# Reordering the opening of a lookup-and-interaction kernel: table load, small ids on 128 partitions, early one-hots

## The chip, the cores and the metric

The kernel runs on one core of a Trainium2 chip. The metric is the device time of one execution in microseconds. The kernel before takes 517.38 us, the median of three runs (516.92 to 517.89).

## What is computed

A recommender model for 2048 tokens. For each token, 26 ids look up rows of 32 floats in 26 tables (1000 to 125000 rows each). Two layers of a compressed interaction network follow, then three dense layers:

```
e  = stack([tbl_f[ids[:, f]] for f in range(26)], axis=1)        # 2048 x 26 x 32
x1 = einsum('bik,bjk,hij->bhk', e, e, W1) + b1                   # h = 128
x2 = einsum('bik,bjk,hij->bhk', x1, e, W2) + b2
z  = sum(concat([x1, x2], axis=1), axis=-1)                      # 2048 x 256
h  = relu(concat([z, dense_ctx], axis=1) @ W_top1 + b_top1)      # 512
h  = relu(h @ W_top2 + b_top2)                                   # 256
y  = h @ W_top3                                                  # 2048 x 1
```

The kernel never forms x1. It sums products of two and of three fields over the 32 positions and multiplies the sums with weights that it derives from W1 and W2 at the start.

## The kernel before

**Tiles.** The tokens are worked in 16 tiles of 128, two tiles to a block. Tiles 0 and 1 are written out, tiles 2 to 13 run in a loop over blocks, 14 and 15 are written out again. For each tile:

- POOL gathers 20 large fields with 20 indirect DMAs (L394) into one of two `rows` buffers; the gathers of tile t wait until tile t - 2 has been transposed (L392).
- The six small tables (five of 1000 rows, one of 1250) stay in SBUF, split into three bf16 parts (`split_small`, L522). A small id is looked up with a matmul: ACT converts the ids of a tile to fp16 (`convert_ids`, L914), DVE compares them with row numbers into 18 one-hot tiles (`find_rows`, L561: 8 for the five tables, 10 for the sixth), PE multiplies the one-hots with the parts (`look_up`, L672: 40 matmuls for group 0, 10 for group 1), and DVE adds the three parts into `rows` (`add_parts`, L580).
- DVE transposes `rows` (L599) and builds, for each half of the tile, the diagonal operand (L617) and the products of pairs of fields (L618 to L627). That is `product_tile`, L589.
- PE makes triple sums from a half in four banks of 4 steps (`triple_banks`, L744); ACT copies them out (L982, L987); PE multiplies them with the first weights (`sum_triples`, L770), the second weights (`sum_cross`, `sum_pairs`) and runs the dense layers (`mlp_result`, L815) of the tile before, in an order written out in `tile` (L850).

**Opening.** PE multiplies W2 by the symmetrised W1 into 26 column sums (L706), four PSUM banks in turn; ACT copies each out (L936). `W2` comes in four parts, for columns 0, 4, 10 and 18 on. Tile 0's lookups go into `acc_first` and `acc_second` between columns 16 and 18 (`look_up_first`, L687). DVE then forms wide weights (`make_wide1`, L461, with the additions of L456), builds tile 0's products after the first part of them, and ends with `make_wide2` (L485). PE transposes the wide weights (L718, L728), ACT copies them (L941, L948), and tile 0 runs to its end before tile 1 starts (`first_tile`, L866; `second_tile`, L883).

**What sets the order.** Every engine runs its own list in program order, and semaphores tie the lists together; a wait holds back all that is listed behind it on that engine. SP issues all loads (L324 to L347) and, tile by tile, moves pieces of the triple sums between partitions. `ids_int` is one buffer: the small ids of tile k + 1 are loaded when tile k's have been converted (L346). Tile 0's ids are converted ahead of ACT's copy of column 4 (L933), tile 1's after the dense input's copies (L1039). One-hots of tile 0 lie in `trip1`, all others in `sums`, whose place is free when the wide weights are done (L648). On SP, the loads of tiles 1 to 3's ids stand behind the eight moves of `dense_w`, which wait for DVE's `split_top` (L341).

The small tables come in two loads onto 125 partitions, the small ids in one onto 125 partitions, the same row of 768 ids to each.

Of the kernel before, what the change touches and what calls it, by code (L numbers as in the profile page):

```python
# [106 lines left out]
def build(nc, dense_ctx, ids, tables, w_top1, w_top2, w1, w2, vectors, ids_small, rows8, rows10, out):  # L107
    ctx = ExitStack()
    with ctx:
# [30 lines left out]
        first_onehots = onehots_in(trip1[:, :, :].rearrange("p j n -> p (j n)"), 0)  # L140
        later_onehots = onehots_in(sums_flat, 0)
        small_parts = sb("small_parts", [SMALL_PARTS, SMALL_CHUNKS, SPLITS, EMB], BF16)
        ids_int = sb("ids_int", [SMALL_PARTS, NSMALL * P], mybir.dt.int32)
# [4 lines left out]
        small_rows = early[0:SMALL_PARTS, 0:SMALL_CHUNKS * EMB]  # L148
# [126 lines left out]
        LOOK_FIRST8, LOOK_FIRST10 = 16, 18  # L275
        IDS_FIRST = 4
# [37 lines left out]
        def _(sp):  # L314
            def load_ids(k):

                sp.dma_start(ids_int[:, :], ids_small[k:k + 1, :].broadcast_to([SMALL_PARTS, NSMALL * P])
                             ).then_inc(ids_int_loaded, 16)

            def load_w2(n):  # L320
# [18 lines left out]
            sp.dma_start(top2[:, :, :], w_top2.rearrange("(m p) n -> p m n", p=P)).then_inc(small_loaded, 16)  # L339

# [59 lines left out]
        def _(dve):  # L400
# [121 lines left out]
            def split_small():  # L522

                dve.wait_ge(small_rows_loaded, 32)
                left = small_rows.rearrange("p (x k) -> p x k", k=EMB)
# [63 lines left out]
            def product_tile(i, q, look=True):  # L589
# [14 lines left out]
                if look:  # L604
                    add_parts(i, q, 1, (q + 1) % 2, 0)
                for h in range(2):
                    if look and h == 1:
                        add_parts(i, q, 1, (q + 1) % 2, 1)
# [14 lines left out]
                    for d in range(NA):  # L623
# [7 lines left out]
                        ALU.mult).then_inc(half_ready, 1)  # L631

            split_small()
            dve.wait_ge(row_of_ready, 1)
            find_rows(0, 0, 0, 0, first_onehots)
# [473 lines left out]
```

## Time and profile before

| | |
|---|---|
| median of the runs | 517.38 us |
| the profiled execution | 516.62 us |
| its span | 514.7 us |
| PE busy | 471.6 us (92%) |
| DVE busy | 370.8 us (72%) |
| ACT busy | 197.8 us (38%) |
| POOL busy | 349.6 us (68%) |
| gathers on POOL | 320, mean 1090 ns |

The span runs from the first instruction to the last of one profiled execution, and all times below count from its start. Busy shares are means over the span; PE's includes the opening, in which it is often idle, and the long even stretch behind it. Matmuls are pipelined, so the ends of neighbours overlap in a timeline; in the chain of work each piece is counted once. In fp32 one matmul of the program appears as two instructions.

### The profile page before, as it was taken

The numbers are of one execution on the slowest core, as the hardware profiler recorded it, in microseconds if no ns is written. First come the engines' busy times: TensorE is split into PE (matmuls) and PEld (weight loads), VectorE is DVE, ScalarE is ACT, GpSimd is POOL, SyncE is SP. The second block draws the span as 40 slices with busy tenths as digits, with TensorE's granted clock in tenths as the row PEclk, the third lists the DMA queues.
The fourth block names the chain that finished last, engine by engine and source line by source line (L and its number), as shares of the span: only waits on it lengthen the run. The fifth ranks groups of instructions, "written<-read, shape, count | busy, mean of one in ns | idle before, by whom it ended". The sixth has DMA issues, their size and how long they took to land.

```text
span 514.7 us, 12771 instructions
## 1 busy us (share of the span) xinstructions
PE 471.6 (92%) x4720; PEld 449.2 (87%) x4720; DVE 370.8 (72%) x1228; ACT 197.8 (38%) x520; POOL 349.6 (68%) x328
## 2 busy tenths in 40 slices
PE   0894987893899999999999999999999999999997
PEld 0452976893899999999999999999999999999995
DVE  1789986949986868778786969686868686848000
ACT  4459433310333424252525252424242433433432
POOL 6877887777777777877777778777877777700000
PEclk9997899896999999999999999999999999999999
DMA  7612020211012120202020211112121212100000
GB/s 187 187 29 74 12 56 14 43 27 43 15 22 49 21 50 17 49 14 55 12 50 19 38 31 28 40 24 44 22 46 22 48 21 48 20 10 10 8 7 0
DMA packets 24341, 19.47 MB, mean 38 GB/s; under 512 B 8935, under 2 KB 21277, under 8 KB 24314
## 3 DMA queue, kind: packets, MB, share of 16 engines
q1 hardware_dynamic: 14074, 13.87, 8.6%
q0 software_dynamic: 10240, 5.26, 8.2%
q8 instruction: 14, 0.23, 0.2%
q14 instruction: 13, 0.11, 0.1%
HBM read 16.05 MB, written 0.01 MB: 31 GB/s over the span
## 4 chain that ended last, share of the span: by engine, by line
PE 83%; DVE 12%; DMA 2%; ACT 1%; issue 1%; SPq 1%; DVEq 0%
PE acc_first L754 21%; PE acc_z L780 18%; PE acc_second L763 15%; PE acc_look L681 6%; PE acc_mlp L840 5%; PE acc_z L789 4%; PE acc_mlp L831 3%; DVE late L456 3%; PE acc_mlp L832 3%; DVE diag L617 2%; DVE pairs L620 2%; DMA weights<-in_L_rec_W 2%; PE acc_mlp L706 2%; PE acc_mlp L846 2%; DVE pairs L627 1%; DVE pairs L624 1%
## 5 line engine op out<-in xcount | busy, mean ns | idle before, releaser
L394 POOL DMA_INDIRECT rows<-in_tbl,ids_all x320 | 348.7, 1090 | 99.3 <-issue 96.9
L754 PE MATMUL acc_first<-diag,pairs 128*127 128x108 f32 x1024 | 142.4, 284 | 15.2 <-DVE pairs L627 15.2
L754 PEld LDWEIGHTS acc_first<-diag,pairs 128*127 128x127 f32 x1024 | 128.0, 197 | 19.3 <-issue 9.5
L617 DVE COPY diag<-raw 32x416 f32<-32x416 f32 x128 | 71.7, 560 | 45.6 <-PE acc_second L763 42.2
L763 PE MATMUL acc_second<-diag,pairs 128*89 128x92 f32 x1024 | 104.5, 246 | 0.0
L982 ACT COPY trip<-acc_first 127x432 f32<-127x432 f32 x128 | 66.4, 518 | 92.8 <-PE acc_first L754 89.6
L780 PE MATMUL acc_z<-trip,weights 127*128 127x128 f32 x832 | 98.2, 276 | 1.0 <-ACT weights L941 1.0
L780 PEld LDWEIGHTS acc_z<-trip,weights 127*128 127x128 f32 x832 | 95.4, 192 | 1.1 <-ACT weights L941 1.1
L763 PEld LDWEIGHTS acc_second<-diag,pairs 128*89 128x89 f32 x1024 | 95.7, 162 | 0.0
L620 DVE TENSOR_TENSOR pairs<-raw 128x288 f32<-128x288 f32 (+8 forms) x288 | 71.3, 320 | 0.0
L584 DVE TENSOR_REDUCE rows<-acc_look 128x160 f32<-128x480 f32 (+1 forms) x30 | 13.6, 453 | 43.3 <-PE acc_look L681 42.9
L627 DVE TENSOR_TENSOR pairs<-raw 128x1152 f32<-128x1152 f32 x32 | 43.2, 1349 | 0.0
L987 ACT COPY trip<-acc_second 89x160 f32<-89x160 f32 x128 | 36.8, 288 | 16.1 <-PE acc_second L763 2.9
L681 PE MATMUL acc_look<-small_parts,sums 125*128 125x96 bf16 x750 | 36.8, 206 | 4.7 <-DVE rows L584 2.4
L624 DVE TENSOR_TENSOR pairs<-raw 128x128 f32<-128x128 f32 (+7 forms) x256 | 40.7, 235 | 0.0
L681 PEld LDWEIGHTS acc_look<-small_parts,sums 125*128 125x128 bf16 x750 | 34.5, 98 | 5.3 <-issue 5.1
L569 DVE TENSOR_SCALAR sums<-ids_half,row_of 125x640 bf16<-125x640 f16 x120 | 38.6, 392 | 0.0
L1015 ACT ACTIVATE late<-acc_mlp,vecs 128x128 f32<-128x128 f32 x32 | 11.8, 367 | 60.5 <-PE acc_mlp L840 60.5
L840 PE MATMUL acc_mlp<-late,top 128*128 128x128 f32 x256 | 34.1, 278 | 0.9 <-ACT late L1011 0.9
L840 PEld LDWEIGHTS acc_mlp<-late,top 128*128 128x128 f32 x256 | 31.0, 192 | 1.4 <-ACT late L1011 1.4
L1011 ACT ACTIVATE late<-acc_mlp,vecs 128x128 f32<-128x128 f32 x64 | 23.5, 368 | 22.5 <-PE acc_mlp L833 22.5
L599 DVE STREAM_TRANSPOSE raw<-rows 128x832 f32<-128x832 f32 x16 | 28.1, 1759 | 0.3
(95 smaller groups left out, 404.1 us busy)
## 6 DMA issues: line engine op xcount, KB each, us to landing
ids_int<-in_ids_small SPq DMA_DIRECT2D x17, 375.0 KB
rows<-in_tbl,ids_all POOLq DMA_INDIRECT x320
gram<-trip SPq DMA_DIRECT2D x112, 8.5 KB
trip<-trip SPq DMA_DIRECT2D x90, 18.0 KB
weights<-in_L_rec_W SPq DMA_DIRECT2D x2, 512.0 KB, 13.6
top<-in_W_top SPq DMA_DIRECT2D x2, 512.0 KB, 4.7
pairs<-in_rows SPq DMA_DIRECT2D x1, 625.0 KB
trip<-trip SPq DMA_DIRECT2D x32, 8.5 KB
```

What stands on the lines that cost most here:

```text
L394: nc.gpsimd.indirect_dma_start(out=rows[t % 2][:, EMB * f:EMB * (f + 1)], out_offset=None, in_=tables[f], in_offset=bass.IndirectOffsetOnA ...
L569: nc.vector.tensor_scalar(onehots[0][:, a].rearrange("p f n -> p (f n)"), ids_half[buf][:, 0:N8 * P], row_of[0:SMALL_PARTS, a:a + 1], None ...
L617: nc.vector.tensor_copy(diag[half % 2][lanes, :, 0:FIELDS, g], x[lanes]).then_inc(half_ready, 1)
L620: nc.vector.tensor_tensor(dst[:, :, OFF_BC[d]:OFF_BC[d] + 2 * (NB_ - d)].rearrange("p t (s l) -> p t s l", s=2), bc[:, :, :, 0:NB_ - d], b ...
L624: nc.vector.tensor_tensor(dst[:, :, OFF_A[d]:OFF_A[d] + NA - d], x[:, :, A0:B0 - d], x[:, :, A0 + d:B0], ALU.mult).then_inc(half_ready, 1)
L627: nc.vector.tensor_tensor(dst[:, :, FIRST:FIRST + CROSS].rearrange("p t (a b) -> p t a b", b=NB_), x[:, :, A0:B0].unsqueeze(3).broadcast_t ...
L681: ins = nc.tensor.matmul(acc_look[:, at:at + SPLITS * EMB], later_onehots[group][:, a, f, :], small_parts[:, first + per * f + a].rearrang ...
L754: ins = nc.tensor.matmul(acc_first[n % 2][0:FIRST, FIELDS1 * G * x:FIELDS1 * G * (x + 1)], pairs[half % 2][:, t, 0:FIRST], diag[half % 2][ ...
L763: ins = nc.tensor.matmul(acc_second[n % 2][0:SECOND, SECOND_FIELDS * G * x:SECOND_FIELDS * G * (x + 1)], pairs[half % 2][:, t, FIRST:COLS] ...
L780: nc.tensor.matmul(acc_z[:, cols], weights1[0:FIRST, j, :], trip1[0:FIRST, j, cols], start=(j == 0), stop=False)
L840: ins = nc.tensor.matmul(acc[:, cols], top2[:, k, P * m:P * (m + 1)], hid1[:, k, cols], start=(k == 0), stop=(k == RES1 - 1))
L982: nc.scalar.copy(trip1[0:FIRST, :, tokens].rearrange("p j (t g) -> p t j g", g=G), acc_first[n % 2][0:FIRST, 0:BANK_STEPS * FIELDS1 * G].r ...
```

## The change

The six small tables are laid out on the host as one array of 128 rows (125 rows of data and three of zeros) and loaded in one run. The small ids go onto 128 partitions; the conversions still read 125. Tile 0's ids are loaded ahead of W2 and the tables, converted ahead of ACT's first column copy, and its one-hots are made ahead of the split of the tables. The ids of tiles 1 and 2 are loaded behind the top weights and ahead of the moves of `dense_w`. Tile 1's are converted ahead of the copy of column 8; its one-hots go into a new place in `pairs[1]`, its lookups after column 20, beside tile 0's after column 15, in the second pair of accumulators. Tile 2's one-hots take the place of tile 1's behind `make_wide2`, and tile 1's products run with `late_look`, in which the additions come one step later. On PE the lookups of tiles 2 and 3 move ahead into the first and second tile. The loops are not changed. The core of the diff:

```diff
-        small_rows = early[0:SMALL_PARTS, 0:SMALL_CHUNKS * EMB]
+        small_rows = early[:, 0:SMALL_CHUNKS * EMB]
...
-        LOOK_FIRST8, LOOK_FIRST10 = 16, 18
-        IDS_FIRST = 4
+        LOOK_EARLY = (15, 20)
+        IDS_FIRST = 8
...
-                sp.dma_start(ids_int[:, :], ids_small[k:k + 1, :].broadcast_to([SMALL_PARTS, NSMALL * P])
+                sp.dma_start(ids_int[:, :], ids_small[k:k + 1, :].broadcast_to([P, NSMALL * P])
...
-            sp.dma_start(small_rows[:, 0:SMALL_BLOCKS8 * EMB].rearrange("p (f r) -> p f r", f=N8),
-                         rows8.rearrange("f (p a) k -> p f (a k)", a=PER8)).then_inc(small_rows_loaded, 16)
-            sp.dma_start(small_rows[:, SMALL_BLOCKS8 * EMB:SMALL_CHUNKS * EMB].rearrange("p (f r) -> p f r", f=N10),
-                         rows10.rearrange("f (p a) k -> p f (a k)", a=PER10)).then_inc(small_rows_loaded, 16)
+            load_ids(0)
             load_w2(0)
-            load_ids(0)
+            sp.dma_start(small_rows, rows_small).then_inc(small_rows_loaded, 16)
...
+            for k in (1, 2):
+
+                sp.wait_ge(ids_half_ready, k)
+                load_ids(k)
 
             sp.wait_ge(top_split, 2 * SPLITS - 1)
             for n, (_a, b) in enumerate(DENSE_PAIRS):
                 sp.dma_start(dense_w[DENSE * n:DENSE * (n + 1), :], top_parts[:, b, :]).then_inc(dense_w_loaded, 16)
-            for k in (1, 2, 3):
-
-                sp.wait_ge(ids_half_ready, k)
-                load_ids(k)
+
+            sp.wait_ge(ids_half_ready, 3)
+            load_ids(3)
...
-                if look:
+                if look and not late_look:
                     add_parts(i, q, 1, (q + 1) % 2, 0)
                 for h in range(2):
                     if look and h == 1:
-                        add_parts(i, q, 1, (q + 1) % 2, 1)
+                        add_parts(i, q, 1, (q + 1) % 2, int(not late_look))
...
+                if look and late_look:
+                    add_parts(i, q, 1, (q + 1) % 2, 1)
+
             dve.wait_ge(row_of_ready, 1)
             find_rows(0, 0, 0, 0, first_onehots)
+            split_small()
+            find_rows(0, 1, 0, 1, second_onehots)
             split_dense()
+            split_top()
+            for k in range(2):
+                for group in range(2):
+                    add_parts(0, k, 0, k, group, (acc_first, acc_second)[group][k])
             set_ones(0)
-            split_top()
-            for group in range(2):
-                add_parts(0, 0, 0, 0, group, (acc_first, acc_second)[group][0])
...
-            find_rows(0, 1, 0, 1)
-            for group in range(2):
-                add_parts(0, 1, 0, 1, group)
-            product_tile(0, 1, look=False)
-            find_rows(0, 2, 0, 0)
-            for group in range(2):
-                add_parts(0, 2, 0, 0, group)
+            product_tile(0, 1, late_look=True)
...
-                if j in (LOOK_FIRST8, LOOK_FIRST10):
-                    look_up_first(int(j == LOOK_FIRST10))
+                if j in LOOK_EARLY:
+                    look_up_early(LOOK_EARLY.index(j), 0)
+                    look_up_early(LOOK_EARLY.index(j), 1)
...
-                look_up(0, 1, 0, 0)
+                look_up(0, 2, 0, 0)
                 sum_cross(0, 0)
-                look_up(0, 1, 0, 1)
...
-                look_up(0, 2, 0, 0)
-                sum_triples(0, 1, 0, TRIPLES_FIRST)
-                look_up(0, 2, 0, 1)
-                sum_triples(0, 1, TRIPLES_FIRST, FIELDS)
-                look_up(0, 3, 0, 0)
+                    if n == LOOK8_AFTER:
+                        look_up(0, 2, 0, 1)
+                    if n == BANKS_PER_TILE - 2:
+                        look_up(0, 3, 0, 0)
+                sum_triples(0, 1, 0, FIELDS)
                 look_up(0, 3, 0, 1)
...
+            convert_ids(0, 0, 0)
             for j in range(FIELDS):
                 if j == IDS_FIRST:
-                    convert_ids(0, 0, 0)
+                    convert_ids(0, 1, 0)
...
-            convert_ids(0, 1, 0)
+            convert_ids(0, 2, 0)
             await_sums()
             for d in range(NB_):
                 own_weights(d)
             act.wait_ge(dense_w_loaded, 16 * STACK)
             for n in range(BANKS_PER_TILE):
                 copy_triples(0, n)
-            convert_ids(0, 2, 0)
+            convert_ids(0, 3, 0)
             first_weights_by_feature()
             second_weights_by_feature()
             copy_second_sum(0, 0)
             copy_first_sum(0, 0)
             for r in range(RESULTS):
                 copy_result(0, 0, r)
-            convert_ids(0, 3, 0)
+            convert_ids(0, 4, 0)
             for n in range(BANKS_PER_TILE):
                 copy_triples(0, BANKS_PER_TILE + n)
-            convert_ids(0, 4, 0)
```

`look_up_early(k, group)` takes the place of `look_up_first(group)`: the same matmuls, for tile k, into accumulator k, after a wait for the split of the tables.

## Rows read from the trace of the kernel before

**Rows 1.** Busy time by stretch: PE, PEld, DVE, ACT, POOL, PEclk, DMA share, GB/s

```profile
134.87:502.70 367.83, 367.83 (x3872) 361.65 (x3872) 265.57 (x843) 137.99 (x354) 245.18 (x229) 1.00 0.14 29
```

**Rows 2.** Chain of work: start, us, what

```profile
14.41 1.85 PE acc_z L706 x2
...
20.70 0.76 PE acc_z L706 x2
...
30.56 1.70 PE acc_first L694 x40
...
34.57 0.32 DVE sums L468
...
99.47 0.90 PE acc_first L754 x8
100.37 0.63 PE acc_second L763 x8
```

**Rows 3.** DMA view, 0 to 30 us; SP timeline; landing of L339

```profile
GB/s 0 0 69 345 305 110 115 122 137 173 305 143 306 238 244 265 284 305 271 202 123 128 123 126 143 138 120 108 62 69 82 363 381 389 235 22 22 0 22 10
...
8.68 12.54 SPq L336 DMA_DIRECT2D trip<-in_W_top  x1
...
DMA to landing us min/median/max: 5.2/5.2/5.2
```

**Rows 4.** DVE groups to 34.6 us; DVE and ACT timelines (start, us, instruction)

```profile
L530 DVE TENSOR_TENSOR pairs<-pairs,small_parts 125x1600 f32<-125x1600 f32 x2 | 3.6, 1825 | 0.1
L527 DVE CAST small_parts<-pairs 125x1600 bf16<-125x1600 f32 x3 | 3.0, 994 | 7.7 <-DMA pairs<-in_rows 7.7
L569 DVE TENSOR_SCALAR trip<-ids_half,row_of 125x640 bf16<-125x640 f16 x8 | 2.7, 406 | 1.9 <-ACT ids_half L920 1.9
...
L576 DVE TENSOR_SCALAR trip<-ids_half,row_of 125x128 bf16<-125x128 f16 x10 | 1.9, 316 | 0.0
...
26.60 0.60 DVE L540 CAST trip<-pairs 128x768 bf16<-128x768 f32 x1
...
32.54 0.66 DVE L584 TENSOR_REDUCE rows<-acc_first 128x160 f32<-128x480 f32 x1
...
21.30 0.83 ACT L920 CAST ids_half<-ids_int 125x768 f16<-125x768 int32 x1
```

**Rows 5.** PE timeline; in brackets the wait before

```profile
88.64 0.60 PE L846 MATMUL acc_mlp<-late,vecs 128*1 128x128 f32 x4 [0.46 <-ACT late L1015]
91.46 1.41 PE L754 MATMUL acc_first<-diag,pairs 128*127 128x108 f32 x8 [2.22 <-DVE pairs L627]
...
107.15 3.13 PE L780 MATMUL acc_z<-trip,weights 127*128 127x128 f32 x26
...
125.00 2.04 PE L754 MATMUL acc_first<-diag,pairs 128*127 128x108 f32 x8 [6.49 <-DVE pairs L627]
...
134.87 1.87 PE L681 MATMUL acc_look<-small_parts,sums 125*128 125x96 bf16 x40 [1.44 <-DVE sums L569]
```

**Rows 6.** Gathers of tiles 0 and 12 on POOL; tile 12's start on PE

```profile
17.91 2.58 POOL L394 DMA_INDIRECT rows<-in_tbl,ids_all  x1 [0.30 <-issue]
...
368.52 1.04 POOL L394 DMA_INDIRECT rows<-in_tbl,ids_all  x1 [0.30 <-issue]
...
399.06 1.13 PE L754 MATMUL acc_first<-diag,pairs 128*127 128x108 f32 x8
```

**Rows 7.** DVE timeline, tile 1

```profile
74.57 1.71 DVE L576 TENSOR_SCALAR sums<-ids_half,row_of 125x128 bf16<-125x128 f16 x10
...
82.01 1.77 DVE L599 STREAM_TRANSPOSE raw<-rows 128x832 f32<-128x832 f32 x1
...
90.06 1.34 DVE L627 TENSOR_TENSOR pairs<-raw 128x1152 f32<-128x1152 f32 x1
```

**Rows 8.** Busy time by stretch, columns as in rows 1

```profile
92.50:95.90 3.40, 3.40 (x22) 3.40 (x22) 3.34 (x12) 0.90 (x3) 2.49 (x4) 0.55 0.32 83
...
125.00:130.00 5.00, 5.00 (x27) 5.00 (x28) 4.88 (x17) 0.84 (x3) 3.78 (x5) 0.53 0.08 13
```

More of the change, by code:

```diff
@@ L104, with build @@
 VECTORS = 2 + (TOP1 + 2 * TOP2) // P
-def build(nc, dense_ctx, ids, tables, w_top1, w_top2, w1, w2, vectors, ids_small, rows8, rows10, out):
+def build(nc, dense_ctx, ids, tables, w_top1, w_top2, w1, w2, vectors, ids_small, rows_small, out):
     ctx = ExitStack()
@@ L140, in build @@
         first_onehots = onehots_in(trip1[:, :, :].rearrange("p j n -> p (j n)"), 0)
+        second_onehots = onehots_in(pairs[1].rearrange("p t c -> p (t c)"), 0)
         later_onehots = onehots_in(sums_flat, 0)
         small_parts = sb("small_parts", [SMALL_PARTS, SMALL_CHUNKS, SPLITS, EMB], BF16)
-        ids_int = sb("ids_int", [SMALL_PARTS, NSMALL * P], mybir.dt.int32)
+        ids_int = sb("ids_int", [P, NSMALL * P], mybir.dt.int32)
         ids_half = [sb(f"ids_half{i}", [SMALL_PARTS, NSMALL * P], F16) for i in range(2)]
         early = pairs[0].rearrange("p t c -> p (t c)")
-        small_rows = early[0:SMALL_PARTS, 0:SMALL_CHUNKS * EMB]
+        small_rows = early[:, 0:SMALL_CHUNKS * EMB]
         dense_rows = early[:, SMALL_CHUNKS * EMB:SMALL_CHUNKS * EMB + TILES * DENSE].rearrange(
@@ L522, in split_small @@
             def split_small():
-                dve.wait_ge(small_rows_loaded, 32)
-                left = small_rows.rearrange("p (x k) -> p x k", k=EMB)
+                dve.wait_ge(small_rows_loaded, 16)
+                left = small_rows[0:SMALL_PARTS].rearrange("p (x k) -> p x k", k=EMB)
                 for n in range(SPLITS):
@@ L587, in add_parts, with product_tile @@
                     mybir.AxisListType.X, ALU.add).then_inc(look_added, 1)
-            def product_tile(i, q, look=True):
+            def product_tile(i, q, look=True, late_look=False):
                 if look:
@@ L685, in look_up, with look_up_early @@
                 ins.then_inc(look_done, 1)
-            def look_up_first(group):
+            def look_up_early(k, group):
                 num, per, first = ((N8, PER8, 0), (N10, PER10, SMALL_BLOCKS8))[group]
-                pe.wait_ge(onehot_ready, PER8 if group == 0 else ONEHOTS)
+                pe.wait_ge(small_split, 2 * SPLITS - 1)
+                pe.wait_ge(onehot_ready, k * ONEHOTS + (PER8 if group == 0 else ONEHOTS))
                 for f in range(num):
@@ L694, in look_up_first @@
                         ins = nc.tensor.matmul(
-                            (acc_first, acc_second)[group][0][:, at:at + SPLITS * EMB],
-                            first_onehots[group][:, a, f, :],
+                            (acc_first, acc_second)[group][k][:, at:at + SPLITS * EMB],
+                            (first_onehots, second_onehots)[k][group][:, a, f, :],
                             small_parts[:, first + per * f + a].rearrange("p s k -> p (s k)"),
@@ L919, in convert_ids @@
                 wait_for(act, onehot_ready, through(i, q, ONEHOTS, ONEHOTS * (more - 1)))
-                nc.scalar.copy(ids_half[buf][:, :], ids_int[:, :]).then_inc(ids_half_ready, 1)
+                nc.scalar.copy(ids_half[buf][:, :], ids_int[0:SMALL_PARTS, :]).then_inc(ids_half_ready, 1)
             act.wait_ge(consts_ready, 2)
@@ L1093 @@
     laid["ids_small"] = _np.concatenate([small, _np.zeros_like(small[:1])])
-    laid["rows8"] = _np.stack([given[f"tbl_{f}"] for f in TABLES8])
-    laid["rows10"] = _np.stack([given[f"tbl_{f}"] for f in TABLES10])
+    small = _np.concatenate([given[f"tbl_{f}"].reshape(SMALL_PARTS, -1) for f in TABLES8 + TABLES10], axis=1)
+    laid["rows_small"] = _np.concatenate([small, _np.zeros_like(small[:P - SMALL_PARTS])])
     nc = _bacc.Bacc("TRN2", target_bir_lowering=False, num_devices=1)
     names = (["dense_ctx", "ids"] + [f"tbl_{n}" for n in range(FIELDS)]
-             + ["W_top1", "W_top2", "L0_rec_W1", "L0_rec_W2", "vectors", "ids_small", "rows8", "rows10"])
+             + ["W_top1", "W_top2", "L0_rec_W1", "L0_rec_W2", "vectors", "ids_small", "rows_small"])
     arrays, args = {}, []
```

1 line of the change is left out of this document (removed).

## Prediction

> **What bounds the kernel now.** First I read the busy time by stage. From 134.87 us to 502.70 us PE is busy for the whole stretch, at full granted clock; before that it is not, as the later parts show [rows 1]. So what the opening saves arrives at the end one for one, as long as nothing else limits the long stretch. The question is when PE can enter it.
>
> Second, the engines' timelines up to that point. PE's first column sum waits 14.41 us for a load of W2; the 40 lookup matmuls of tile 0 take 1.70 us in the chain, and DVE begins the wide adds at 34.57 [rows 2]. From there to the end of the second weights the order of work is not touched by the change. Tile 1 starts on PE at 91.46 after 2.22 us of waiting, tile 2 at 125.00 after 6.49, both for DVE, and at 134.87 PE waits once more, 1.44 us, for tile 4's one-hots [rows 5]. Those three places are what the reordering aims at.
>
> Third, the DMA view of the first 30 us, in slices of 0.75 us. From 15 to 21 us the DMA engines move about 125 GB/s with loads still outstanding; at 23 to 25 us they move 363 to 389. SP stands 12.54 us at L336, and the second top weights land 5.2 us after their issue [rows 3]. That is a third of the rate, as if most DMA engines had run out of work while a few still carried the loads on 125 partitions.
>
> Last, the gathers. POOL never waits for rows to come free in any amount worth naming; it simply issues 320 of them. Tile 12's last one ends at 368.52 + 1.04 = 369.56, and PE starts that tile at 399.06 [rows 6]. That distance of 29.5 us is the room for the whole gain, since an earlier PE does not move POOL.
>
> **The change, part by part.**
>
> *Loads.* Order now: ids, W1, vectors, tile 0's small ids, first W2 part, the tables in one load, the rest. SP had eleven loads out by 8.68 us [rows 3], so issuing sets no end. From W1's end at about 4.5 us, 384 + 256 + 800 + 384 + 512 + 512 KB = 2.9 MB lie ahead of dense_ctx. At 363 GB/s, the rate of the 128-row loads late in the opening [rows 3], that is 8.0 us, so SP leaves L336 near 12.5 instead of 21.2. The first W2 part lands near 6.5, and PE starts 8 us earlier. Bounds: at the 202 GB/s of the slower slices L336 ends near 19; at 389 GB/s near 12.
>
> *Tile 1's ids.* Their load is now queued behind the top weights, past L336: 12.5 + 0.5 + 5.2 us for the top weights + 393 KB at 363 GB/s, 1.1 us, gives 19.3. ACT converts them ahead of copy j = 8, in order, so the copies of banks 8 and later queue behind that wait, and PE behind its four banks, at j = 12. I take 20.0 for the landing, bounds 19 and 26 (the slower rate of above).
>
> *From there to the wide adds.* On PE: 0.83 us of conversion [rows 4] and one copy, 1.4 together; nine sums at 0.76 [rows 2] = 6.8; two lookups of 50 matmuls, 2.1 each (1.70 x 50/40) = 4.3; tail of the additions 0.7. Sum 13.2. On DVE, which by then has found tile 0's rows and split the tables (3.6 + 3.0 us), it is 0.9 + 4.6 for the second one-hots (2.7 + 1.9), 5.9 for both other splits (26.60 to 32.54) and 1.8 for two tiles' additions [rows 4]: also 13.2. So the wide adds start at 33.2 instead of 34.57: gain 1.3. The 8 us of earlier start are thus mostly spent on waiting for the second ids. Ends: 32 to 39, gain +2.5 to -4.5. PE's hole at j = 12 is covered by nothing.
>
> *Middle, at equal start of the wide adds.* PE ends tile 0's results at 88.64 + 0.60 = 89.2. DVE ends its one-hots at 74.57 + 1.71 = 76.3; they are tile 2's now, and tile 1's lookup, done early, no longer stands between. The transposition and first half follow, 90.06 + 1.34 - 82.01 = 9.4 us [rows 7], ready at 85.7. So PE starts tile 1 at 89.2, not 91.46. It runs 8 banks of 0.90 + 0.63 us, two thirds of the lookups, 2.1, sums of 2 x 3.1 less overlap, 6.0, a copy's wait 0.4, the last lookup 0.4 [rows 2, 5]: tile 2 can start at 110.4. DVE: second half to 93.5, tile 2's last lookup at 94.2 (after bank 2), one-hots of tile 3 4.3, transposition 1.9, lookup of tile 3 done at 102.0, addition 0.7, half 7.5: 110.2. So 110.4 takes the place of 125.00. From there to tile 4's first one-hots DVE needs what it needed, 9.9 us: 120.3 instead of 134.87. Gain 14.6. What is late next is this same wait: PE reaches it at 116.5 and stands some 4 us instead of 1.44.
>
> *Clock.* After waits of 2.22 and 6.49 us the granted clock fell (0.55 in the 3.40 us after the first, 0.53 in the 5.00 us after the second); after 1.44 it did not [rows 1, 5, 8]. A wait of 4 us is nearer to those that fell. The 3.4 us at half clock cost 1.7 us of PE work [rows 8]; I take 2.0, bounds 0 and 4 (the latter with a fall in the opening hole too).
>
> *Gathers.* Tile t's last gather must precede PE's start of tile t by: landing, 1.0 us allowed (no row shows it), transposition 1.9, two halves 15.0, additions 0.9, first one-hots 2.6, less the 6.0 us PE works before that lookup (three banks, and 12 cross sums at 3.13/26) = 15.4. Of 29.5 us that leaves 14.1. Nothing of the change moves the gathers: POOL works without holes. So the gain is capped near 14.1, give or take 1.5 for how POOL's long gathers fall.
>
> One group could move that cap. The gather at 17.91 took 2.58 us where 0.94 is usual [rows 6], beside both the crowded loads and DVE's table split. If the crowding did it, POOL regains some 3 us and the cap rises to 17. The Trainium skill, "SBUF — State Buffer", section "SBUF: two separate sides", says instead that a DVE operation in a two-port mode keeps POOL from writing descriptors; by that the split, still there, costs the gathers the same, and the cap stays. I leave it at 14.1.
>
> *Smaller edits.* The zero rows add 3 of 128 rows; the dense and top splits move behind no one who waits (their loads to dense_w are needed near 50 us, cover 12 us and more); set_ones is 0.1 us. Later small-id loads use all DMA engines and land sooner, with no one waiting. Cost nothing.
>
> **Sum.** 1.3 + 14.6 - 2.0 = 13.9, under a cap of 14.1. With two limits so near each other I take 13.5. The profiled execution took 516.62 us (514.7 of it span); the median is 517.38, 0.76 above. 517.4 - 13.5 = 503.9.
>
> **Rivals.**
> 1. *The second ids come late, or the clock falls in the opening hole.* The hole at j = 12 is 2 to 7 us long; for a fall there speak the falls after other holes [rows 8], against it that PE works right up to it. Wide adds at 36 to 39 and up to 2 us more of half clock: gain 6 to 11, time 506 to 511.
> 2. *The 128-row loads spread no better* (the change doesn't do what it says): ids and tables keep few DMA engines, L336 ends near 21, the second ids land near 27.8, the wide adds start near 41.0, 6.4 us late; 14.6 - 6.4 - 2.0 leaves 6.2: 511.2. Against it: the first slices, with loads of 128 rows, run at 345 GB/s [rows 3]. The Trainium skill, "DMA: Bandwidth & Descriptors", section "Why a DMA increments its semaphore by 16 and not by 1", lets a load use the largest number of engines up to 16 that divides its slowest dimension: 5 for 125, 16 for 128. By that rule this rival falls, and the third of the rate seen above agrees with 5/16; as no row shows the small ids on 128, I leave it 0.06.
> 3. *Gathers are quicker and the opening clean*: gain 16, time 501.4.
> 4. *Slower:* the wait for tile 1's ids ahead of copy j = 8 holds ACT, and through four full banks PE, past the point where the middle's 12.6 us are used up: landing after about 34 us. That would take an L336 stall ending near 27 instead of 12.5. At a landing of 37, 3 us later still, 520.4. Against it: 21.2 is the end with two crowded loads ahead.
> 5. *No change:* the same wait landing at 34.
>
> **How the numbers follow.** Forecast 0.55, rival 1 0.25, rival 2 0.06, rival 3 0.08, rival 4 0.04, rival 5 0.02. A measurement here can tell about 0.2%, 1 us, from no change. Faster 0.94, same 0.02, slower 0.04. The forecast's own range is 502 to 506; with most of rivals 1 and 3 the range is 501.3 to 509.0.
>
> **What would show it.** Right: PE's first sum near 6.5; second conversion near 20 and a PE hole of 2 to 3 us ahead of j = 12; wide adds at 32 to 35; tile 1 without a wait on DVE; tile 2 near 109; one wait of about 4 us for tile 4's one-hots, then PE busy to the end; transpositions of late tiles starting right after their gathers. Wrong: L336 still ending near 21; small waits of PE in each late tile, which would say that the gathers set the pace; a long stretch at low clock before 35 us.

## The result, and the profile after

The changed kernel takes 510.41 us, the median of four runs (509.34 to 510.93); the kernel before, in four runs beside it, 517.31 (516.92 to 517.89). The ratio is 0.9864, interval 0.9852 to 0.9876: faster by 6.9 us, where 13.5 were forecast, and above the range of 501.3 to 509.0. The span of the profiled execution fell from 514.7 to 507.6. (The ratios in this document leave out executions more than 1.5% above the quickest of their kernel, while medians and ranges hold all; without those the medians of e2, e4, e7 and e8 below are 508.3, 511.3, 517.0 and 511.4.)

First the loads. SP's timeline of the changed kernel (start, us, instruction), and the DMA view of its first 30 us in slices of 0.75 us:

```profile
6.62 7.75 SPq L334 DMA_DIRECT2D trip<-in_W_top  x1
...
15.40 6.50 SPq L318 DMA_DIRECT2D ids_int<-in_ids_small  x2
```

```profile
GB/s 0 0 62 301 351 247 192 120 237 331 400 412 397 416 436 396 352 204 102 14 90 44 415 384 386 399 292 21 1 22 225 240 98 4 22 0 22 19 3 22
```

Where rows 3 had 12.54 us of standing and some 125 GB/s, SP now stands 7.75 us and the loads of 128 rows move at 396 to 436 GB/s. Next, PE's and ACT's timelines (in brackets the wait before):

```profile
8.79 1.84 PE L706 MATMUL acc_z<-pair_w,weights 128*128 128x452 f32 x2 [8.79 <-DMA weights<-in_L_rec_W]
...
22.02 1.03 PE L706 MATMUL acc_z<-pair_w,weights 128*128 128x452 f32 x2 [1.17 <-ACT sums L937]
...
25.16 1.86 PE L694 MATMUL acc_first<-small_parts,trip 125*128 125x96 bf16 x40
```

```profile
20.70 0.83 ACT L920 CAST ids_half<-ids_int 125x768 f16<-125x768 int32 x1 [2.31 <-DMA ids_int<-in_ids_small]
```

The second conversion is at 20.70 and PE's hole ahead of column 12 is 1.17 us. Up to here the opening goes nearly as forecast. Then DVE's timeline:

```profile
19.01 0.99 DVE L528 CAST small_parts<-pairs 125x1600 bf16<-125x1600 f32 x1
27.16 2.74 DVE L570 TENSOR_SCALAR pairs<-ids_half,row_of 125x640 bf16<-125x640 f16 x8 [7.15 <-PE acc_first L694]
...
38.85 0.40 DVE L469 COPY sums<-pair_w 128x452 f32<-128x452 f32 x1
```

Here the expected gain went. Tile 1's ids are converted by 21.53, but its one-hots start at 27.16, and the bracket names not ACT but PE's lookups of tile 0: DVE waits for the end of the 40 matmuls that start at 25.16. The wide adds begin at 38.85, 4.3 us later than the 34.57 of rows 2.

The middle, on PE's timeline again, and the busy time by stretch (us, PE, PEld, DVE, ACT, POOL, granted clock, DMA share, GB/s):

```profile
93.81 1.13 PE L755 MATMUL acc_first<-diag,pairs 128*127 128x108 f32 x8
...
115.23 1.10 PE L755 MATMUL acc_first<-diag,pairs 128*127 128x108 f32 x8
...
125.47 3.38 PE L680 MATMUL acc_look<-small_parts,sums 125*128 125x96 bf16 x40 [4.10 <-DVE sums L570]
...
130.06 1.18 PE L755 MATMUL acc_first<-diag,pairs 128*127 128x108 f32 x8
```

```profile
125.47:130.00 4.53, 4.53 (x46) 4.53 (x47) 3.86 (x12) 0.00 (x0) 3.52 (x4) 0.50 0.10 15
...
137.32:498.00 360.68, 360.56 (x3769) 354.19 (x3768) 254.57 (x814) 134.03 (x346) 246.81 (x225) 1.00 0.14 30
```

The waits of 2.22 and 6.49 us of rows 5 are gone; one of 4.10 is left, and behind it the granted clock is 0.50, the lower level, so that the lookup takes 3.38 us instead of 1.87. The same products start at 137.32 in the kernel before:

```profile
137.32 0.92 PE L754 MATMUL acc_first<-diag,pairs 128*127 128x108 f32 x7
```

So 7.3 us are gained at this point, and 7.1 at the end of the span: from here to the end PE is full, as before, and tile follows tile at 27.0 us.

### The profile page after: what moved, and what is told of

Its sections match the earlier page's. It is cut to its first block, busy times and chain, and to the rows that moved or that the text cites. A ratio compares the mean times of both kernels' runs of the same rounds, so it can differ in the third digit from the quotient of the medians.

```text
span 507.6 us, 12773 instructions
## 1 busy us (share of the span) xinstructions
PE 469.2 (92%) x4720; PEld 447.0 (88%) x4720; DVE 369.4 (73%) x1228; ACT 197.5 (39%) x520; POOL 352.4 (69%) x328
## 4 chain that ended last, share of the span: by engine, by line
PE 83%; DVE 10%; SPq 3%; ACT 2%; DMA 1%; issue 1%; DVEq 0%; ACTq 0%
PE acc_first L755 21%; PE acc_z L781 18%; PE acc_second L764 15%; PE acc_look L680 6%; PE acc_mlp L841 6%; PE acc_z L790 4%; PE acc_mlp L832 3%; PE acc_mlp L833 3%; DVE late L457 3%; PE acc_mlp L847 2%; SPq L334 2%; DVE diag L618 1%; DVE pairs L621 1%; DMA ids_int<-in_ids_small 1%; PE acc_z L809 1%
## 5 line engine op out<-in xcount | busy, mean ns | idle before, releaser
L755 PE MATMUL acc_first<-diag,pairs 128*127 128x108 f32 x1024 | 139.7, 280 | 13.5 <-DVE pairs L628 13.5
L755 PEld LDWEIGHTS acc_first<-diag,pairs 128*127 128x127 f32 x1024 | 125.5, 193 | 17.4 <-DVE pairs L628 13.6
L764 PE MATMUL acc_second<-diag,pairs 128*89 128x92 f32 x1024 | 102.8, 244 | 0.0
L618 DVE COPY diag<-raw 32x416 f32<-32x416 f32 x128 | 70.2, 549 | 38.0 <-PE acc_second L764 34.5
L764 PEld LDWEIGHTS acc_second<-diag,pairs 128*89 128x89 f32 x1024 | 94.0, 159 | 0.0
L628 DVE TENSOR_TENSOR pairs<-raw 128x1152 f32<-128x1152 f32 x32 | 43.1, 1348 | 0.0
L988 ACT COPY trip<-acc_second 89x160 f32<-89x160 f32 x128 | 36.8, 288 | 14.5 <-PE acc_second L764 0.9
L600 DVE STREAM_TRANSPOSE raw<-rows 128x832 f32<-128x832 f32 x16 | 28.2, 1763 | 17.3 <-DMA rows<-in_tbl,ids_all 17.3
L625 DVE TENSOR_TENSOR pairs<-raw 128x128 f32<-128x128 f32 (+7 forms) x256 | 40.7, 233 | 0.0
L570 DVE TENSOR_SCALAR sums<-ids_half,row_of 125x640 bf16<-125x640 f16 x112 | 36.1, 393 | 0.1
```

The costliest lines, as they stand in the source:

```text
L618: nc.vector.tensor_copy(diag[half % 2][lanes, :, 0:FIELDS, g], x[lanes]).then_inc(half_ready, 1)
L625: nc.vector.tensor_tensor(dst[:, :, OFF_A[d]:OFF_A[d] + NA - d], x[:, :, A0:B0 - d], x[:, :, A0 + d:B0], ALU.mult).then_inc(half_ready, 1)
L628: nc.vector.tensor_tensor(dst[:, :, FIRST:FIRST + CROSS].rearrange("p t (a b) -> p t a b", b=NB_), x[:, :, A0:B0].unsqueeze(3).broadcast_t ...
L755: ins = nc.tensor.matmul(acc_first[n % 2][0:FIRST, FIELDS1 * G * x:FIELDS1 * G * (x + 1)], pairs[half % 2][:, t, 0:FIRST], diag[half % 2][ ...
L764: ins = nc.tensor.matmul(acc_second[n % 2][0:SECOND, SECOND_FIELDS * G * x:SECOND_FIELDS * G * (x + 1)], pairs[half % 2][:, t, FIRST:COLS] ...
L988: nc.scalar.copy(trip2[0:SECOND, :, tokens].rearrange("p j (t g) -> p t j g", g=G), acc_second[n % 2][0:SECOND, 0:BANK_STEPS * SECOND_FIEL ...
```

## Experiments

Theory A at the outset: the change loses 5.2 us to the wait that `find_rows` contains and keeps the rest. Theory B: the second ids or the clock in the opening lose it. Theory C: the gathers hold PE as soon as it comes earlier. "Tile 3" and "tile 15" below are PE's starts of these tiles in the profiled execution: 155.9 and 477.9 before, 148.8 and 470.8 after. Behind tile 15 every run has the same 36.8 us.

### The opening: e1, e2, e7

e1 lets the one-hots of tile 1, whose place `pairs[1]` nobody has read yet, start without the wait. e2 brings tile 1's ids forward. e7 has both edits.

```diff
-            def find_rows(i, q, more, buf, onehots=later_onehots):
+            def find_rows(i, q, more, buf, onehots=later_onehots, shared=True):
...
-                    if a == 0:
+                    if a == 0 and shared:
                         wait_for(dve, look_done, through(i, q, 2, 2 * more - 1))
...
-            find_rows(0, 1, 0, 1, second_onehots)
+            find_rows(0, 1, 0, 1, second_onehots, shared=False)
```

```diff
+            sp.wait_ge(ids_half_ready, 1)
+            load_ids(1)
             sp.dma_start(dense_rows, dense_ctx.rearrange("(n p) d -> p n d", p=P)).then_inc(dense_loaded, 16)
...
-            for k in (1, 2):
-                sp.wait_ge(ids_half_ready, k)
-                load_ids(k)
+            sp.wait_ge(ids_half_ready, 2)
+            load_ids(2)
```

> The changed kernel, with tile 1's early one-hots no longer waiting for a lookup to be done (their place in pairs[1] has no earlier reader). Theory A, this wait on PE's lookup of tile 0 cost the opening 5.2 us: one-hots of tile 1 start near 21.6 instead of 27.2, the wide adds near 33.7 instead of 38.9, time near 505.2. Theory B, the late second ids set the wide adds: start of the wide adds within 1 us of 38.9, time 509.5 to 510.5. Theory C, the gathers already set the pace of the late tiles: wide adds earlier, but time still 510.

> The changed kernel, with tile 1's ids loaded ahead of dense_ctx, so that ACT does not wait for them at column 8. Theory A: PE loses its hole of 1.2 us before column 12, its lookup of tile 0 ends 1.2 us earlier and everything after moves with it: wide adds at 37.7, time near 509.2. Theory B: the wide adds move to about 33, time near 505. Theory C: 510.

> The changed kernel without the wait of tile 1's one-hots and with tile 1's ids ahead of dense_ctx. Theory A: wide adds near 32.4, PE's wait for tile 4's one-hots unchanged at about 4 us; the opening would give 6.5 us more than the change, but the late tiles' room for gathers ends near 5 us: time 504 to 505.5.

DVE's timeline of e1:

```profile
21.37 2.56 DVE L570 TENSOR_SCALAR pairs<-ids_half,row_of 125x640 bf16<-125x640 f16 x8 [2.04 <-ACT ids_half L920]
...
34.55 0.66 DVE L585 TENSOR_REDUCE rows<-acc_first 128x160 f32<-128x480 f32 x1 [2.41 <-PE acc_first L694]
35.50 0.40 DVE L469 COPY sums<-pair_w 128x452 f32<-128x452 f32 x1
```

The one-hots start at 21.37, the wide adds at 35.50 in e1, 36.64 in e2 and 31.44 in e7, instead of 38.85. Tile 3 follows: 146.6, 147.9, 142.8. Yet the times are 513.74 us (507.37 to 514.36, ratio 0.9896, 0.9824 to 0.9968), 512.79 (506.74 to 522.2; 0.9826, 0.978 to 0.9872) and 518.72 (514.64 to 523.41; 1.0003, 0.9936 to 1.0069): e7, the earliest of the three at tile 3, is the last at the end. Theory A is right about the opening, and the end is set elsewhere. In e1 the intervals from tile to tile are 27.0 us from tile 3 up to tile 10 and then 27.4, 31.3, 28.5 and 27.2. So theory A's times for e1 (505.2) and e7 (504 to 505.5) were missed.

### The two halves alone: e3, e6

e3 is the kernel before with the new loads and their order only (tables in one load on 128 rows, small ids on 128 partitions and ahead of W2). e6 is the changed kernel with the loads of before; its edit is shown, e3 makes the reverse one in the kernel before.

```diff
-                sp.dma_start(ids_int[:, :], ids_small[k:k + 1, :].broadcast_to([P, NSMALL * P])
+                sp.dma_start(ids_int[:, :], ids_small[k:k + 1, :].broadcast_to([SMALL_PARTS, NSMALL * P])
...
-            load_ids(0)
+            sp.dma_start(small_rows[:, 0:SMALL_BLOCKS8 * EMB].rearrange("p (f r) -> p f r", f=N8),
+                         rows8.rearrange("f (p a) k -> p f (a k)", a=PER8)).then_inc(small_rows_loaded, 16)
...
             load_w2(0)
-            sp.dma_start(small_rows, rows_small).then_inc(small_rows_loaded, 16)
+            load_ids(0)
```

> The kernel before, with only the loads of the change: tables in one run and small ids on 128 partitions, tile 0's ids first. Nothing of the order on PE, DVE and ACT is touched. Theory A: PE starts at 8.8, the wide adds near 29 instead of 34.6, time near 511.7, that is the loads alone give most of what the whole change gave. If the loads only shift idle time, the wide adds stay within 1 us of 34.6 and the time at 517.

> The changed kernel with the old loads: tables in two runs and small ids on 125 partitions, tables ahead of the ids. Theory A: the second ids land near 29, ACT and PE stand at columns 8 and 12 for them, the lookup of tile 0 ends near 36, the one-hots of tile 1 wait for that, wide adds near 48, which eats the gain of the middle: time 518 to 520, slower than before. If the order were worth its 13 us of the middle whatever the loads, time near 508.

e3: 516.47 us (512.37 to 525.7), ratio 0.9967 (0.9928 to 1.0007), no difference that can be told; its wide adds start at 28.48, 6.0 us earlier, tile 3 at 151.9 and tile 15 at 473.9, 4.0 earlier. Nothing holds PE late in its profiled execution, and yet its runs lie 13 us apart. e6: 520.87 us (519.75 to 522.3), 1.0079 (1.005 to 1.0108): slower than before; its wide adds start at 49.76. The reordering needs the loads, since it puts two tiles' ids and one-hots ahead of the wide adds.

### What holds the late tiles: e4, e5, e8

e4 moves tile 3's second lookup in the loop from behind the third bank to behind the fifth (`LOOK8_AFTER` from 2 to 4; the second tile keeps 2). In e5 POOL's first gather waits for the first part of W2 and starts at 10.06 us instead of 3.61. e8 has the edits of e1, e2 and e4.

```diff
-        LOOK8_AFTER, LOOK10_AFTER = 2, 5
+        LOOK8_AFTER, LOOK10_AFTER = 4, 5
...
-                    if n == LOOK8_AFTER:
+                    if n == 2:
```

```diff
             pool.wait_ge(ids_loaded, 16)
+            pool.wait_ge(w2_loaded[0], 16)
```

> The changed kernel, with the lookup of the five small tables after bank 4 instead of bank 2 of each tile in the loop. In the changed kernel PE stands 4.1 us in tile 2 for tile 4's one-hots and then runs some 5 us at half clock. Theory A: that wait and the slow stretch behind it lie on the path, 4.1 + 2.1 us; with PE given two more banks ahead of it the wait falls under 1 us, the clock holds, time near 504. Theory C, gathers set the pace: time stays within 1 us of 510.

> The changed kernel, with POOL's first gather held back until the first part of W2 has landed, about 5.3 us later than now. By the room worked out for the late tiles (distance of PE's start of a tile to its last gather, less 15.4 us) about 5 us are left in the changed kernel, so the time rises by 0 to 1 us: 510 to 511.5. Theory C, gathers already set the pace: the whole 5.3 us show, 515.5.

> All three edits together: no wait of tile 1's one-hots, tile 1's ids early, lookup of the five tables after bank 4. Theory A: no wait and no slow clock in tile 2, wide adds near 32.4; the later lookup also gives the gathers about 4 us more room. Gains 6.5 + 6.2 us over the changed kernel, held by the gathers to about 9.5: time near 501, with PE waiting a little in the late tiles.

e4 starts tile 3 at 142.9, 5.9 us earlier, and ends at 514.28 us (507.12 to 518.3; 0.9861, 0.9829 to 0.9893). e5 starts tile 3 at 148.8, like the changed kernel, and ends at 521.96 (520.55 to 524.79; 1.0101, 1.0062 to 1.014): 6.45 us of later gathers cost 11.6 in time, more than either theory had expected. e8 starts tile 3 at 138.4, 10.4 us earlier, and ends at 515.26 (507.69 to 515.7), where 501 was expected. Groups of 130 to 470 us (count | busy, mean ns | idle before, releaser), of the changed kernel, then of e8:

```profile
L395 POOL DMA_INDIRECT rows<-in_tbl,ids_all x230 | 252.4, 1097 | 70.1 <-issue 70.1
...
L680 PE MATMUL acc_look<-small_parts,sums 125*128 125x96 bf16 x560 | 27.6, 206 | 0.0
...
L600 DVE STREAM_TRANSPOSE raw<-rows 128x832 f32<-128x832 f32 x12 | 21.2, 1765 | 17.3 <-DMA rows<-in_tbl,ids_all 17.3
```

```profile
L395 POOL DMA_INDIRECT rows<-in_tbl,ids_all x233 | 262.4, 1126 | 71.0 <-issue 71.0
...
L680 PE MATMUL acc_look<-small_parts,sums 125*128 125x96 bf16 x550 | 27.1, 206 | 11.3 <-DVE rows L585 11.3
...
L600 DVE STREAM_TRANSPOSE raw<-rows 128x832 f32<-128x832 f32 x12 | 21.3, 1772 | 87.3 <-DMA rows<-in_tbl,ids_all 87.3
```

DVE already waits for gathered rows in the changed kernel, 17.3 us in all, but PE does not feel it. In e8 DVE waits 87.3 us, and PE 11.3 us for the additions behind the transposition. Each wait costs more than itself; one of them on e8's PE:

```profile
296.78 0.60 PE L680 MATMUL acc_look<-small_parts,sums 125*128 125x96 bf16 x10 [2.42 <-DVE rows L585]
...
297.78 1.97 PE L755 MATMUL acc_first<-diag,pairs 128*127 128x108 f32 x8
299.55 1.44 PE L764 MATMUL acc_second<-diag,pairs 128*89 128x92 f32 x8
```

After 2.42 us of waiting the same matmuls that took 1.09 and 0.80 take 1.97 and 1.44, and the interval of that tile is 31.3 us instead of 27.0. But these losses do not add up from tile to tile. POOL has nothing but its 0.30 us between two gathers to the end, so it does not wait for PE, and PE's starts follow the gathers. POOL's and PE's timelines of e8, the last gather of tile 14 and PE's start of it:

```profile
433.70 0.94 POOL L395 DMA_INDIRECT rows<-in_tbl,ids_all  x1 [0.30 <-issue]
```

```profile
451.64 1.14 PE L755 MATMUL acc_first<-diag,pairs 128*127 128x108 f32 x8
```

From 434.64 to 451.64 it is 17.0 us. In every tile ahead of which PE waited over 0.5 us (27 in e1, e2, e4, e5, e7 and e8) this distance is 16.9 to 18.8, the larger values behind long waits. In the changed kernel it is 20.3 or more up to tile 14.

### Fewer gathers: e9, e10, e12, and the changed kernel again: e11

e9 is e8 with 18 gathers a tile, as shown; e12 is e8 with 19, e10 the changed kernel with 18. e11 is the changed kernel without an edit.

```diff
-                for f in range(LARGE):
+                for f in range(LARGE if t < 2 else 18):
...
-                dve.wait_ge(gathered[q], i * (16 * LARGE) + 16 * LARGE)
+                dve.wait_ge(gathered[q], i * (16 * 18) + 16 * LARGE)
```

> e8 with 18 instead of 20 gathers for tiles 2 to 15 (the last two large fields of these tiles keep the rows of tiles 0 and 1, so their part of the output is not the reference's). In e8 PE starts tile 3 at 138.4 and then stands for DVE in eight late tiles. Theory C, the gathers set the pace: 18 gathers at the 1.45 us of e8 are 26.1 us a tile, less than PE's 27.0, so PE's starts stand 27.0 apart from tile 3 on, tile 15 at 138.4 + 12 x 27.0 = 462.4, and with 36.8 behind it and 1.9 around the span 501.1 us, 500 to 503. Rival D, what e8 loses late is not the gathers (DVE's own work or the clock alone): the waits stay and the time stays at 508 to 516.

> e8 with 19 instead of 20 gathers for tiles 2 to 15 (the last large field of these tiles keeps the rows of tiles 0 and 1). Theory C: 19 gathers at 1.44 us are 27.4 us a tile beside PE's 27.0. In e8 the gathers end at about 463 and PE starts tile 15 13.7 us later, at 476.5; here they end near 3.6 + 2 x 28.7 + 14 x 27.4 = 444.6, which lets PE start tile 15 at 458 at the earliest, before the 462.4 that its own pace gives: 501 to 503.5, with few small waits. If the gathers' own stretching beside DVE grows with the room they get, up to 506. Rival D: 508 to 516.

> The changed kernel with 18 instead of 20 gathers for tiles 2 to 15 (same part left out as in e9). Theory C: in the changed kernel PE's starts already stand 27.0 us apart from tile 3 on, so the gathers do not yet hold it and nothing is gained: 509 to 511, tile 15 near 470.8. Rival D2, the gathers' traffic slows DVE or PE in every tile also where nobody waits: 1 us a tile and more would go, 498 or less.

> The changed kernel itself, beside the three others on their chip. If the wide scatter of e1, e4 and e8 (507 to 518) comes with the waits on gathers, this one stays within 509 to 511.5. If it is the chip's, it scatters as they do.

e9: 496.87 us (496.67 to 497.06), ratio 0.9572 (0.9518 to 0.9625). e12: 498.36 (496.82 to 500.24), 0.9614 (0.9556 to 0.9671). Both keep 27.0 us a tile to the end, and PE's wait of 11.3 us is 0.0. They came out 3.1 and 2.6 us under their expected ranges: tile 3 starts at 136.5 and 135.8 here instead of e8's 138.4, and the last interval is 24.8 us in every kernel that nothing holds, where I had put 27.0. Groups of e9:

```profile
L680 PE MATMUL acc_look<-small_parts,sums 125*128 125x96 bf16 x550 | 27.0, 206 | 0.0
...
L600 DVE STREAM_TRANSPOSE raw<-rows 128x832 f32<-128x832 f32 x12 | 21.2, 1768 | 0.1
```

e10: 510.47 (508.64 to 511.35), the changed kernel's own time: there, gathers hold nothing yet, and rival D2 falls. e11: 510.75 (509.56 to 518.98). The one run of 518.98, and e3's scatter, leave open how much of the wide scatter of e1, e4 and e8 belongs to the gathers. e9 and e12 stay below e8's shortest run, 507.69, in all their runs. So theory C stands: with its opening repaired, the changed order is held by its gathers, and one gather in twenty less is enough to free it.

### Why the gathers take longer: e13 to e16

In the changed kernel POOL needs 448.8 us from its first gather to the end of its last, in e8 459.2. Taking 0.942 us, the usual duration, from each of the 320 leaves 50.2 us over in the changed kernel and 60.6 in e8. Sorting the gathers by what DVE does when they start gives this for e8 after 150 us: 40 us over in all, of which 35 belong to 21 gathers that start in the eight short products of L625, and 0.5 to 46 that start in the copies of L618. POOL's and DVE's timelines of e8:

```profile
357.01 0.97 POOL L395 DMA_INDIRECT rows<-in_tbl,ids_all  x1 [0.30 <-issue]
358.29 3.27 POOL L395 DMA_INDIRECT rows<-in_tbl,ids_all  x1 [0.30 <-issue]
361.86 0.95 POOL L395 DMA_INDIRECT rows<-in_tbl,ids_all  x1 [0.30 <-issue]
```

```profile
358.24 1.25 DVE L625 TENSOR_TENSOR pairs<-raw 128x128 f32<-128x128 f32 x8
359.40 1.34 DVE L628 TENSOR_TENSOR pairs<-raw 128x1152 f32<-128x1152 f32 x1
360.67 0.24 DVE L585 TENSOR_REDUCE rows<-acc_look 128x32 f32<-128x96 f32 x1
360.83 2.35 DVE L618 COPY diag<-raw 32x416 f32<-32x416 f32 x4
```

The gather of 358.29 spans the short products, the long one and the addition, and ends in the copies. e13 is e8, e14 the changed kernel and e16 e1, each with the four copies moved in between the short products; e15 is e8 with the long product (L628) ahead of the short ones.

```diff
-                    for g in range(G):
-                        lanes = slice(EMB * g, EMB * (g + 1))
-                        nc.vector.tensor_copy(diag[half % 2][lanes, :, 0:FIELDS, g], x[lanes]).then_inc(half_ready, 1)
...
                     for d in range(NA):
                         nc.vector.tensor_tensor(
                             dst[:, :, OFF_A[d]:OFF_A[d] + NA - d],
                             x[:, :, A0:B0 - d], x[:, :, A0 + d:B0], ALU.mult).then_inc(half_ready, 1)
+                        if d % 2:
+                            g = d // 2
+                            lanes = slice(EMB * g, EMB * (g + 1))
+                            nc.vector.tensor_copy(diag[half % 2][lanes, :, 0:FIELDS, g], x[lanes]
+                                                  ).then_inc(half_ready, 1)
```

> e8 with the four copies into diag (0.55 us each) moved from the head of each half to behind every second of the eight short products, so that these no longer stand in one run. No arithmetic is changed. Theory E, the run of short products is what holds a gather: of the 60.6 us by which the gathers exceed 0.94 us each in e8, the two thirds that start in the short products shrink, POOL's first to last falls from 459.2 to under 440, PE's starts stand 27.0 apart from tile 3 on, tile 15 starts near 463: 499 to 505. Rival F, any two-input product holds them alike: the excess stays near 60, 508 to 516.

> The changed kernel with the same move. PE is not held by gathers there, so by both theories the time stays at 509 to 512; by E POOL's first to last falls from 448.8 to under 435, by F it stays at 445 to 455.

> e1 with the same move as e13. By E the late waits of e1 go, PE keeps 27.0 us a tile from tile 3 (146.6) on, tile 15 starts near 146.6 + 11 x 27.0 + 24.8 = 468.4 and the time is 468.4 + 36.8 + 1.9 = 507. By F 513.7 as in e1, 507 to 514.

> e8 with the long product of a half (1.34 us) ahead of the eight short ones instead of behind them. A gather that starts in the short products took up to 3.3 us, past the long one. If it is held by the short run and the long product together, it now ends with the short run: excess 60 to about 40, POOL 440 to 450, time 503 to 510. If the short run alone does it or any two-input product, no change: 508 to 516.

e13: **499.12 us** (498.27 to 499.21), ratio 0.9651 (0.9631 to 0.967), the fastest kernel here that computes everything; e8's shortest run took 507.69. POOL needs 441.4 us, 42.7 over. POOL's and DVE's timelines of e13, and its groups of 130 to 470 us:

```profile
342.31 1.77 POOL L395 DMA_INDIRECT rows<-in_tbl,ids_all  x1 [0.30 <-issue]
...
349.80 1.78 POOL L395 DMA_INDIRECT rows<-in_tbl,ids_all  x1 [0.30 <-issue]
```

```profile
342.25 0.47 DVE L622 TENSOR_TENSOR pairs<-raw 128x128 f32<-128x128 f32 x2
342.64 0.53 DVE L628 COPY diag<-raw 32x416 f32<-32x416 f32 x1
343.01 0.38 DVE L622 TENSOR_TENSOR pairs<-raw 128x96 f32<-128x96 f32 x2
343.42 0.54 DVE L628 COPY diag<-raw 32x416 f32<-32x416 f32 x1
```

```profile
L395 POOL DMA_INDIRECT rows<-in_tbl,ids_all x231 | 244.6, 1059 | 70.4 <-issue 70.4
...
L682 PE MATMUL acc_look<-small_parts,sums 125*128 125x96 bf16 x550 | 27.0, 206 | 0.1
```

The gathers caught in the short products now take 1.8 instead of 3.3 us, and PE's wait falls from 11.3 to 0.1. e16: 505.96 us (505.88 to 507.08), 0.9789 (0.9766 to 0.9812), 27.0 a tile to the end. e14: 510.52 (510.0 to 511.78), unchanged as expected, but POOL still needs 448.2 us, 49.5 over: here theory E, which had under 435, missed. Without a DVE that follows the gathers, spreading makes the longest ones shorter (2.6 instead of 5.0 us) and more of them a little long (47 over 1.2 us instead of 26). The gain is in the kernels in which DVE waits for gathers in each tile; that it then meets them at the same place each time is a reading that was not tested by itself. e14 and e16 differ in one thing, the wait in `find_rows`, and in time by 4.6 us. e15: 541.77 us (536.7 to 546.07), 1.0442 (1.0384 to 1.05), above both of its expected ranges: in the profiled execution, the longest, POOL needs 487.7 us. POOL's and DVE's timelines of e15:

```profile
357.86 5.01 POOL L395 DMA_INDIRECT rows<-in_tbl,ids_all  x1 [0.30 <-issue]
```

```profile
357.80 1.35 DVE L624 TENSOR_TENSOR pairs<-raw 128x1152 f32<-128x1152 f32 x1
359.07 1.28 DVE L630 TENSOR_TENSOR pairs<-raw 128x128 f32<-128x128 f32 x8
360.26 2.44 DVE L570 TENSOR_SCALAR sums<-ids_half,row_of 125x640 bf16<-125x640 f16 x8
```

A gather caught at the start of the long product is now held through it, the short ones and the one-hots. e8, e13 and e15 give DVE the same operations in another order. So where a gather meets DVE's list decides, and not the amount of DVE's work.

## Why the prediction was wrong

**Loads.** Right in kind, 2 us optimistic: the SP stall ends at 14.4 instead of 12.5, PE's first sum is at 8.79 instead of 6.5. The second ids are converted at 20.70, forecast 20.0; the hole on PE is 1.17 us, and the column behind it takes 1.03 us and the next ones 0.92, so that no low clock follows in this execution.

**From there to the wide adds: the step that failed.** "It is 0.9 + 4.6 for the second one-hots" took them to start when their ids are converted. I had read the wait for ids in `find_rows` and not the second wait in the same function, for the lookups of the tile before, which protects a place that all later tiles share and that this tile does not use. It costs 27.16 - 21.53 = 5.6 us. The term was +1.3 and measured -4.3. Taking the wait away moves the wide adds from 38.85 to 33.85 in e16, beside the forecast 33.2; there DVE still waits 0.64 us for PE's lookups of tile 1. So 5.0 of the 5.6 us between term and measurement are the wait, and in time it is 4.6 (e14 and e16). e1, with the same opening as e16, begins the wide adds at 35.50 only. There the second ids leave PE a hole of 2.21 us, the granted clock behind it is 0.60 for 2.65 us, and DVE waits 2.41 us for the lookups. The opening that the change left, in six executions (the changed kernel, e4, e5, e10, e11 and e14), begins the wide adds between 38.3 and 41.1.

**Middle.** From the wide adds to the wait at tile 4's one-hots it was 100.3 us before (134.87 - 34.57) and is 86.6 (125.47 - 38.85): 13.7, forecast 14.6. The wait left is 4.10 us, forecast 4.

**Clock.** Forecast 2.0: the four steps from the lookup to the next products take 130.06 - 125.47 = 4.59 us instead of 2.45, 2.1. The sum is -4.3 + 13.7 - 2.1 = 7.3, and 7.1 is measured.

**The cap by gathers: mis-sized, and hidden by the first error.** Since PE came too late to meet it, it cost the changed kernel nothing (e10). With only the wait taken away, the result would not have been 503.9 but e1's 513.74 (507.37 to 514.36). Two things were wrong.

The distance from a tile's last gather to PE's start was put at 15.4 us. In the tiles ahead of which PE waits it is 16.9 at least, mostly 17.1, which makes the cap 12.4 instead of 14.1. The transposition begins 1.4 to 1.6 us after the last gather there, where 1.0 was allowed, and PE's last wait is for the additions behind the transposition and not for one-hots.

The larger error was "an earlier PE does not move POOL". POOL's run, from its first gather to the end of its last, takes 446.0 us before, 448.8 in the changed kernel and 453.4 in e11, and 456.6 to 463.9 in the six kernels in which PE waits for late tiles (e1, e2, e4, e5, e7, e8). e5 is one of them, 459.1, with PE no earlier than in the changed kernel and only the gathers later; e6's 456.3 hold 4.6 us in which POOL waits for DVE. So the stretch goes with DVE following the gathers, and not with the early PE as such; e13 and e15 show that the order in DVE's list then sets how long the gathers take. In e1 the last gather ends at 460.2 instead of the 449.5 of before, and of the 9.3 us that PE is ahead at tile 3, 3.0 are left at tile 15. e7 and e8, whose last gathers end at 467.4 and 462.7 (452.4 in the changed kernel), have medians above the changed kernel's, though one run of e8 is below it. The lower clock behind long waits adds some 1.6 us to a tile's distance, 18.7 instead of 17.1, and does not add up.

With both causes out of the way, e16 is the forecast case: 505.96, 10.9 under its 516.82 of before, within the forecast's own 502 to 506. The gain is 2.6 us short of 13.5; tile 1 starts 56.5 us after the wide adds there (90.4 - 33.85), and 55.0 in the changed kernel, and the granted clock is lower for 9 us on the way. Busy time by stretch, of e16 and of the changed kernel, from 26 to 35 us after the wide adds in both:

```profile
59.85:68.85 9.00, 5.95 (x45) 5.79 (x44) 8.46 (x50) 3.98 (x8) 6.87 (x7) 0.81 0.12 24
```

```profile
64.85:73.85 9.00, 6.84 (x66) 6.49 (x64) 8.46 (x50) 5.92 (x13) 7.17 (x7) 1.00 0.11 21
```

What lowers the clock there was not tried.

**Rivals.** Rival 1 named the time (506 to 511) and the start of the wide adds (36 to 39), but its cause is not in the profiled execution of the changed kernel, and there the agreement is luck. The cause does occur: in e11, the same kernel, the ids come later, the hole is 2.51 us, the clock falls and the wide adds begin at 41.09. PE's timeline and the busy time by stretch of e11:

```profile
22.60 1.48 PE L706 MATMUL acc_z<-pair_w,weights 128*128 128x452 f32 x2 [2.51 <-ACT sums L937]
```

```profile
22.60:25.40 2.80, 2.80 (x5) 1.33 (x6) 0.00 (x0) 1.79 (x4) 1.93 (x3) 0.58 0.55 152
```

Rival 3, quicker gathers, fell too: relieved loads did not shorten the gathers (448.8 us against 446.0). The long gathers beside the table split are still there, as in POOL's timeline of the changed kernel:

```profile
17.54 2.58 POOL L395 DMA_INDIRECT rows<-in_tbl,ids_all  x1 [0.31 <-issue]
```

## What to carry to other kernels

When a helper that was written for the steady loop is called earlier, list every wait inside it, with the buffer that each protects; a wait for a buffer that this call does not use is a cost with no cause. When a gain is capped by a second engine, ask whether its pace stays the same once its consumer waits for it, and try the cap by itself: one gather in twenty less showed it here (e12). Where a queue and DVE disturb each other, the order within DVE's list can be worth more than the amount of work in it: four copies moved gave 498.3 to 499.2 us where e8 had 507.7 to 515.7.

## What was not expected of the hardware

Indirect gathers of 0.94 us took up to 3.3 (e8), 5.0 (the changed kernel) or 5.7 us (e15) when they started in a run of two-input products, and next to nothing more when they started in copies, one-hots or a transposition (e8: 46 gathers in the copies with 0.5 us over in all). The Trainium skill, "SBUF — State Buffer", section "SBUF: two separate sides", says that a DVE operation in a two-port mode, an fp32 copy among them, keeps POOL from writing descriptors until it ends. The traces agree in that many long gathers end just after an operation of DVE: e13's gather of 342.31 ends at 344.08, 0.12 us after the copy of 343.42 to 343.96. But of e8's 21 gathers over 1.3 us behind 150 us, nine end in the middle of the long product. And the copies of 32x416, of which no run here shows whether they run in such a mode, do not hold a gather that starts in them. Which operation of a run holds it was not settled: e15 shows that it is not the short products alone.
